# A graph layer with a feed-forward block: 47 instead of 36 edge tiles of x gathered before the projection

## The diff under test

Seven edge tiles (0 to 6) are gathered once into `vbuf`, `carry` and `row`, which the edge stage first writes a little later. The ring has 32 slots instead of 28, two of them new in `xg_more` and two in `qT` and `hq`, which only the last stage uses. With the eight tiles in `x_in` this makes 47 tiles gathered in the first stage, spread by the count of finished tiles there, and 33 left for the edge stage. Three waits change with it: VectorE waits before its first two writes of `carry`; `fixrow` is cleared after 67 normalized tiles; and the first three loads of the last stage, which wait for `XA` normalized tiles, wait for 47 instead of 36.

```diff
-    XS = 28
+    XO = 7
+    XS = 32
     XI = 8
-    XA = XS + XI
+    XA = XO + XS + XI
+    MORE = 6
...
-        xg_more = sb("xg_more", [P, 4, D])
+        xg_more = sb("xg_more", [P, MORE, D])
...
         def x_slot(t):
 
-            if XS <= t < XA:
-                return x_in[:, (t - XS) // 2, t % 2, :]
-            i = t if t < XS else (t - XA) % XS
+            if t < XO:
+                return (vbuf[:, 0, :], carry[:, 0, :], vbuf[:, 1, :], carry[:, 1, :], row[:, 1, 0, 0:D], row[:, 1, 1, 0:D], row[:, 1, 2, 0:D])[t]
+            if XO + XS <= t < XA:
+                return x_in[:, (t - XO - XS) // 2, (t - XO - XS) % 2, :]
+            i = t - XO if t < XO + XS else (t - XA) % XS
...
-            for t in range(GR):
-                gather_x(t)
+            for i in range(GR):
+                gather_x(XO + 1 + i)
...
-            early = (8, 9, 10, 11, 12, 13, 14, 15, 4, 5, 6, 7, 20, 21, 22, 23, 24, 25, 26, 27)
-            for n, t in enumerate(early):
-                gp.wait_ge(lo1_done, 8 + 5 * n // 2)
+            early = (0, *range(9, 24), 28, 29, 30, 31, 5, 6, 7, 8)
+            for n, i in enumerate(early):
+                gp.wait_ge(lo1_done, 8 + 2 * n)
                 gp.sem_inc(pool_gate, 1)
-                gather_x(t)
+                gather_x(XO + i)
...
-            gp.sem_inc(pool_gate, 1)
-            for t in range(16, 20):
-                gather_x(t)
+            gp.wait_ge(shifted, C)
+            for n in range(GR + XO):
+                gp.wait_ge(lo1_done, 8 + 2 * (len(early) + n))
+                if n >= GR:
+                    gp.wait_ge(x_got2[x_sem(n - GR)[0]], 16)
+                gp.sem_inc(pool_gate, 1)
+                gather_x(XO + 24 + n if n < GR else n - GR)
             for j in range(XI):
...
-                gather_x(XS + j)
+                gather_x(XO + XS + j)
...
-                for t in range(XA + 22 * (G - 2) // 9, XA + 22 * (G - 1) // 9):
-                    gp.wait_ge(normed, t - (XS if t >= XA + XS else XA) + 1)
-                    if x_sem(t)[1] > 32:
-                        gp.wait_ge(x_got2[x_sem(t)[0]], x_sem(t)[1] - 16)
+                for t in range(XA + 11 * (G - 2) // 6, XA + 11 * (G - 1) // 6):
+                    gp.wait_ge(normed, t - (XS if t >= XA + XS else XA - XO) + 1)
+                    gp.wait_ge(x_got2[x_sem(t)[0]], x_sem(t)[1] - 16)
                     gp.sem_inc(pool_gate, 1)
                     gather_x(t)
 
+            gp.wait_ge(normed, XA + 20)
             ch.link(gp.memset(fixrow[:], 0.0))
...
+                if isinstance(t, int) and t < 2:
+                    ve.wait_ge(normed, 2 * t + 2)
                 ch.mark(ve.tensor_tensor(heads(carry[:, r % 2, :]), heads(prev), over(wc[:, b, 1, :, r + 1], DH), ALU.mult))
```

More of the change, by code:

```diff
@@ L377, in x_sem @@
         def x_sem(t):
-            j = t if t < XS else t - XS if t < XA else (t - XA) % XS
-            return j, 16 * (1 + sum(u % XS == j for u in range(XS, min(t, XA - 1) + 1)) + sum((u - XA) % XS == j for u in range(XA, t + 1)))
-        def x_slot(t):
-            if XS <= t < XA:
-                return x_in[:, (t - XS) // 2, t % 2, :]
-            i = t if t < XS else (t - XA) % XS
-            if i < 8:
-                return xg[:, i // GR, i % GR, :]
-            if i < 12:
-                return xg_more[:, i - 8, :]
-            if i < 16:
-                return prod[:, i - 12, :, :].rearrange("p h d -> p (h d)")
+            if t < XO:
+                return XS - XO + t, 32
@@ new lines, in x_sem, with flat @@
+            if t < XO + XS:
+                return t - XO, 16
+            if t < XA:
+                return t - XO - XS, 32
+            j = (t - XA) % XS
+            return j, 16 * (1 + (t - XA) // XS + 1 + (j < XI or j >= XS - XO))
+        def flat(ap, i):
+            return ap[:, i * D:(i + 1) * D]
+        def x_slot(t):
+            if t < XO:
+                return (vbuf[:, 0, :], carry[:, 0, :], vbuf[:, 1, :], carry[:, 1, :], row[:, 1, 0, 0:D], row[:, 1, 1, 0:D], row[:, 1, 2, 0:D])[t]
+            if XO + XS <= t < XA:
+                return x_in[:, (t - XO - XS) // 2, (t - XO - XS) % 2, :]
+            i = t - XO if t < XO + XS else (t - XA) % XS
+            if i == 0:
+                return xg_more[:, 0, :]
+            if i < 9:
+                return xg[:, (i - 1) // GR, (i - 1) % GR, :]
+            if i < 14:
+                return xg_more[:, i - 8, :]
+            if i == 14:
+                return qT[:].rearrange("p k d -> p (k d)").bitcast(F32)
+            if i == 15:
+                return hq[:].rearrange("p a k f -> p (a k f)")
+            if i < 18:
+                return flat(mB[:].rearrange("p h q -> p (h q)"), i - 16)
@@ L393, in x_slot @@
             if i < 20:
-                return Wsb[:, i - 16, :, :].rearrange("p h d -> p (h d)")
-            if i < 22:
-                return awb[:].rearrange("p h d -> p (h d)")[:, (i - 20) * D:(i - 19) * D]
+                return (tailrow, fixrow)[i - 18][:, 0:D]
             if i < 24:
[L398 to L401, removed]
+                return prod[:, i - 20, :, :].rearrange("p h d -> p (h d)")
@@ L403, in qm_tile @@
+            if i < 28:
+                return Wsb[:, i - 24, :, :].rearrange("p h d -> p (h d)")
+            if i < 30:
+                return flat(awb[:].rearrange("p h d -> p (h d)"), i - 28)
+            return (wbb[:], zrow[:, 0:D])[i - 30]
         def qm_tile(b, k):
```

## The computation

```python
def gnn(x, v_src, v_tgt):                  # x is already layer-normalized
    for h in range(8):
        Wx = x @ Ws[h] + Wb[h]
        s = Wx[v_tgt] @ a_w[h, :64] + Wx[v_src] @ a_w[h, 64:] + a_b[h]
        alpha = segment_softmax(leaky_relu(s, 0.2), v_tgt)
        outs.append(segment_sum(alpha[:, None] * Wx[v_src], v_tgt))
    return stack(outs, axis=1).reshape(n, 512)

x = x + gnn(layernorm(x), src, dst)
x = x + ffn(layernorm(x))                  # ternary weights, inputs rounded to 8 bits
```

## Baseline

| Quantity | Value |
|---|---|
| Time, median of 3 runs | 700.59 us (699.14 to 703.94) |
| Profiled execution: its own time | 706.83 us |
| Profiled execution: span of the profile | 705.0 us |
| VectorE busy | 584.5 us (83%) |
| TensorE matmul busy | 552.6 us (78%) |
| ScalarE busy | 451.0 us (64%) |
| GpSimd busy | 419.1 us (59%) |
| DMA, mean over the span | 186 GB/s |

### One profiled run, no edit

The page is one execution under the profiler, slowest core; times in us unless marked ns, Lnnn a source line. Parts: engine busy times, 40 slices in busy tenths (PEclk is TensorE's granted clock), DMA queues, the critical chain, the costliest instruction groups (busy, mean ns, idle before and its releaser), DMA issues. The chain is left out here.

```text
span 705.0 us, 11834 instructions
## 1 busy us (share of the span) xinstructions
PE 552.6 (78%) x2848; PEld 398.6 (57%) x2848; DVE 584.5 (83%) x1740; ACT 451.0 (64%) x1016; POOL 419.1 (59%) x393
## 2 busy tenths in 40 slices
PE   5799999488999999899999986117777777777775
PEld 3567666366877777678877765014444444444443
DVE  6889898768969788689979778239999999999996
ACT  2488887446656555647556551048888888888884
POOL 4723263577777777777777740177666656665620
PEclk9899999689999999989999999555555555555555
DMA  8789885303344333653344332479999999999962
GB/s 217 241 284 302 293 290 172 100 4 95 110 159 136 96 109 117 194 167 110 94 171 132 101 108 109 175 97 165 294 277 279 284 286 273 278 274 291 273 159 112
DMA packets 54739, 130.90 MB, mean 186 GB/s; under 512 B 15582, under 2 KB 15582, under 8 KB 52280
## 3 DMA queue, kind: packets, MB, share of 16 engines
q1 hardware_dynamic: 31432, 86.64, 34.9%
q0 software_dynamic: 23280, 43.99, 30.3%
HBM read 87.41 MB, written 43.54 MB: 186 GB/s over the span
## 5 line engine op out<-in xcount | busy, mean ns | idle before, releaser
L917 PE MATMUL bank_pair<-Whi,xThi 128*128 128x512 f32 x320 | 135.2, 423 | 19.2 <-DVE vbuf L1247 19.2
L918 PE MATMUL bank_pair<-Wlo,xThi 128*128 128x512 f32 x320 | 128.6, 402 | 0.0
L563 POOL DMA_INDIRECT ssrc<-src_table,gather_i x80 | 85.8, 1072 | 30.4 <-issue 21.6
L568 POOL DMA_INDIRECT sdst<-dst_table,gather_i x80 | 86.8, 1085 | 24.4 <-issue 23.5
L726 ACT ACTIVATE xThi<-bank_pair 128x512 fp32r<-128x512 f32 x80 | 47.7, 596 | 81.8 <-PE bank_pair L899 80.5
L921 PE MATMUL bank_pair<-Whi,xTlo 128*128 128x512 f32 x320 | 87.7, 396 | 0.0
L917 PEld LDWEIGHTS bank_pair<-Whi,xThi 128*128 128x128 f32 x320 | 61.7, 193 | 32.4 <-issue 13.5
L988 PE MATMUL bank_pair<-identF,vbuf 128*128 128x128 f32 x160 | 39.3, 427 | 44.1 <-ACT vbuf L793 44.1
L921 PEld LDWEIGHTS bank_pair<-Whi,xTlo 128*128 128x128 f32 x320 | 61.5, 192 | 14.5
L918 PEld LDWEIGHTS bank_pair<-Wlo,xThi 128*128 128x128 f32 x320 | 61.9, 193 | 11.1
L988 PEld LDWEIGHTS bank_pair<-identF,vbuf 128*128 128x128 f32 x160 | 31.4, 223 | 61.3 <-issue 31.7
(11 more groups left out here) (276 smaller groups left out, 1361.7 us busy)
## 6 DMA issues: line engine op xcount, KB each, us to landing
x_in<-in_x SPq DMA_DIRECT2D x54, 512.0 KB, 5.8
edge_rows<-row SPq DMA_DIRECT2D x19, 1064.0 KB, 4.5
out<-prod SPq DMA_DIRECT2D x39, 512.0 KB, 5.6
xg<-in_x SPq DMA_DIRECT2D x15, 512.0 KB, 6.8
row<-in_x SPq DMA_DIRECT2D x9, 512.0 KB, 6.8
ssrc<-src_table,gather_i POOLq DMA_INDIRECT x80
sdst<-dst_table,gather_i POOLq DMA_INDIRECT x80
Wsb<-in_L_gnn_Ws SPq DMA_DIRECT2D x4, 256.0 KB, 7.6
```

Source lines behind the costliest of these rows:

```text
L563: gp.indirect_dma_start(ssrc[:, G % TB, r, :], None, src_table, bass.IndirectOffsetOnAxis(ap=gather_i[:, G, 1, r:r + 1], axis=0), bounds_c ...
L568: gp.indirect_dma_start(sdst[:, G % TB, r, :], None, dst_table, bass.IndirectOffsetOnAxis(ap=gather_i[:, G, 0, r:r + 1], axis=0), bounds_c ...
L917: pe.matmul(ps[:], hi, Whi[:, c, :], start=(c == 0), stop=False)
L918: pe.matmul(ps[:], hi, Wlo[:, c, :], start=False, stop=False)
```

## On the chip

Faster: a run takes 0.72% less time than it did.

| | before | after |
|---|---|---|
| Median | 700.42 us (699.14 to 703.94, 6 runs) | 696.03 us (694.3 to 698.0, 6 runs) |
| Ratio | | 0.9928, 95% interval 0.99 to 0.9956 |
| Span of the profiled execution | 705.0 us | 696.2 us |

A forecast was written before the change was run, and what follows sets the result against it. The prediction took GpSimd's gather issue to set the edge stage's pace: 700.6 us less 12 us for eleven gathers fewer, plus 1 us for first-stage contention, gives 689.6 us. It predicted 689.5 us, between 684 and 698.

The forecast's parts named there:

- GpSimd's even 8 instructions in 10 us: Edge stage, about 138 to 433 us: GpSimd's steady gather issue, idle time put down to issue, sets the pace.
- counting 12 of 13.8 us as gained: Edge stage: 11 x gathers fewer at 1.25 us each free 13.8 us of GpSimd; 12 us counted as gain.
- waits at the start of the stage: Start of the edge stage: waits there stay, so only 12 of the 13.8 us are counted.
- The price in the first stage: First stage, mostly its last third: 11 added gathers, 2.9 MB, cost 1 us for contention; DMA engines 0.88 busy.
- The way to the other side: First stage 10 us longer, edge stage gains nothing because gather landing limits it: 710 us; slower by over 1%: 0.07.
- The later loads of the last stage: First three last-stage loads wait for 47 normalized tiles, about 10 us later; counted as nothing, perhaps 2 us.

## Afterwards

### Why the prediction was right in its mechanism and too large in its size

**The main cause.** The gain comes from eleven gathers fewer in the edge stage, whose pace GpSimd sets by issuing gathers one after the other. Left out of the old kernel's edge stage and moved nowhere, eleven of them took it from 701.7 to 689.4 us. Issued a second time in the changed kernel, eleven cost 12.5 us (708.55 against 696.03 us), and 14.5 us with the first gather of the stage one group later (707.63 against 693.12 us, on one chip). In the traces the edge stage, from the first table gather to the gather that follows its last stored rows, went from 310.2 us (mean of two) to 300.1 us (mean of three). So the argument held that GpSimd's even 8 instructions in 10 us, with idle time put down to issue, mark it as the engine that sets the pace. Each of these experiments takes away or adds whole gathers, the issue together with its 256 KB, and none parts the two. What speaks for the issue is that in the kernel before none of the 204 gathers but the first started more than 0.4 us after the end of the one ahead of it, while the DMA engines were 0.09 to 0.66 busy in the 10 us stretches from 140 to 430 us.

**The step that failed: counting 12 of 13.8 us as gained.** The forecast valued the eleven gathers at 1.25 us each, kept back 2 us for waits at the start of the stage that "stay", and took off 1 us for the first stage: 11 us. In the old kernel alone that size was right: eleven gathers left out gave 12.2 us, though by their 1.38 us in the stream (281.9 us for 204) they would be worth 15.2 us. In the changed kernel the term measured 10.2 us instead of 12, the shortening of the edge stage in the traces. By the traces' means 0.9 us of it went back for later tables (3.6 to 4.5 us after their store) and 0.5 us for a first stage whose end scatters more than that: 8.8 us. In the timed runs the gain was 7.6 us between the means of 18 and 34 runs, give or take 1.3; 4.4 us in the comparison that the forecast was made for (interval 3.1 to 7.0 us of 700.4 us), and 8.5 and 9.9 us between the medians of two later ones. The forecast of 11 us was too large by about 3 us on all runs, and by 6.6 us on the first comparison. Why that comparison shows only half of what the traces do was not found.

**A wait that the forecast didn't see.** It said that the waits at the start of the stage stay as they are. The change added one: with seven tiles gathered outside the ring, the ring's first slot is free only after eight normalized tiles, and its refill stands in GpSimd's queue before the table gathers of the fourth group. GpSimd stood still there for 3.5, 4.1 and 5.5 us in three traces. That looks like the missing microseconds, and it isn't: with that gather one group later the wait vanished from the trace, while the median stayed at 694.2 us, against a mean of 694.4 us of the change. In the kernel with eleven first-stage gathers left out the same edit gave 693.4 to 692.4 us, and with eleven issued twice 708.6 to 707.6 us. The last two pairs differ by about 1 us each, the second across two chips. So the gap, though it was on the engine that sets the pace, was worth at most about 1 us. In the traces with 33 gathers in the changed order the edge stage took 300.2 us with the wait (mean of four) and 298.8 us without (mean of two): of waits of 3.5 to 5.5 us 1.4 us remained, and most was made up later in the stage. Only the traces with eleven gathers issued twice differ by more, 316.3 and 308.9 us, one execution each, which their medians don't bear out.

**The price in the first stage.** The forecast counted 1 us for 2.9 MB more through DMA engines that were 0.88 busy. With eleven of the 47 gathers left out again the kernel took 693.4 us, the unedited change beside it 692.9 us: no price that the medians show. The traces show one of 0.4 to 2 us, not in the stage itself but behind it: the edge stage's first table gather came 4.0 to 5.3 us after the tables' store instead of 3.3 to 3.6 us. With the eleven left out it was 3.4 us again. That the store was slowed by gathers still under way fits the traces, but was not tested apart from their number.

**The way to the other side**, a first stage 10 us longer and an edge stage that gains nothing, is refuted on both counts: the tables' store, which ends the first stage, was issued at 126.5 us with 36 gathers there and at 127.1 us with 47 (means of five and six traces), and the edge stage became 10.2 us shorter.

**The later loads of the last stage**, counted as nothing, held SyncE's queue for 10.9 us in the first trace of the change, which the trace of before doesn't show. No run separates their effect, but the traces show no price: VectorE waits for no stored row in the edge stage, and from the gather that follows its last rows to the end the kernel took 261.0 to 261.8 us before and 260.6 to 261.4 us after.

What stays open: the old kernel with eleven gathers left out of its edge stage has the same 36 and 33 gathers, and as little wait, as the changed kernel with eleven left out of its first stage and its first gather one group later. The one measured 0.9819 of the kernel before (0.9764 to 0.9873), the other 0.9855 (0.9813 to 0.9897), and their edge stages 296.0 and 299.5 us in one trace each. So some 2 to 3 us of what the change lacks lie, if they are more than scatter, neither in the wait nor in the first-stage gathers; the different order and places of the tiles were not tested. And with 204 gathers in the edge stage and the wait removed, the changed kernel should have stood within 0.4% of the old one. It measured 1.0104 of it (1.0048 to 1.0159), though its traced execution has the same edge stage as before (308.9 us against 309.5 and 311.0 us; that execution was the shortest of its six). The gathers added there came directly behind their twins and read the same rows, which the old kernel's don't; that this costs time was not tested.

### What to carry to other kernels

An engine that issues at an even rate with no idle time but its own issue gap can set the pace even at a busy share of 0.79, as GpSimd did here; the test is to leave some of its instructions out, with nothing moved. A gap on that engine near the start of a long pipelined stage need not be paid at the end, so price it by taking away what causes it, not by its length: here 3.5 to 5.5 us of gap were worth at most about 1 us. Two traces of one kernel lay 5 us apart here, so a gain of that size is read from many runs, and a stage's price from several traces.

### What the runs showed of the hardware

- A gather occupies GpSimd nearly independently of what it moves: before, the score gathers took 1,072 and 1,085 ns and the 256 KB x gathers into `xg` 1,091 ns, with 0.3 us between any two. By "DMA: Bandwidth & Descriptors" of the Trainium skill, section "SWDGE vs HWDGE vs iDMA", the descriptors of DMAs issued from GpSimd are computed by a program on GpSimd itself. These rows fit that, as the time on GpSimd goes by the gather and not by its bytes; no run shows the computing of descriptors itself.
- About a quarter of the gathers took 1.1 to 1.5 us instead of 1.0 (54 of 204 in the first trace of before, 56 of 193 in that of the change). What lengthens them was not tested.
- A store issued by SyncE, on the other DMA path, landed later when more gathers were issued just before it: 390 KB in 2.4 to 2.6 us with 36 first-stage gathers, in 2.9 to 4.2 us with 47. The same page and section of the Trainium skill says that inside each DMA engine the two paths feed different queues, which are served in turn. That would have such a store share the engines with the gathers, and the direction agrees; no run here shows the serving in turn itself.
